# Writing out VectorE's and ScalarE's programs in a four-layer graph-attention kernel

**Trace summary.** One profiled execution on the slowest core, in us unless ns is written; L12 is line 12 of the kernel. 1 busy time (PEld: TensorE's weight loads), 2 busy tenths in 40 slices (PEclk: granted clock), 3 DMA queues, 4 the chain that ended last, 5 costly groups with the idle time before them and its releaser, 6 DMA issues. The chain is left out here.

```text
span 5603.1 us, 91672 instructions
## 1 busy us (share of the span) xinstructions
PE 4907.3 (88%) x24003; PEld 2338.8 (42%) x24113; DVE 4812.3 (86%) x8845; ACT 2005.9 (36%) x2798; POOL 1199.5 (21%) x1368
## 2 busy tenths in 40 slices
PE   2788888888784699999999999699999999999999
PEld 2444444444441334444444443444444454444444
DVE  5999999999997389999988989698888868888888
ACT  2566666666652455555555553100000010000000
POOL 2666667666672000000000000000000000000000
PEclk8999999999997699999999999699999989999999
DMA  6777777777762111111111110122112111121120
GB/s 225 241 250 241 250 245 245 252 249 241 249 228 78 61 38 46 39 47 39 47 47 39 46 45 2 61 76 75 68 68 68 67 61 63 64 88 72 64 88 14
DMA packets 149457, 628.35 MB, mean 112 GB/s; under 512 B 29312, under 2 KB 37888, under 8 KB 91584
## 3 DMA queue, kind: packets, MB, share of 16 engines
q1 hardware_dynamic: 78384, 482.58, 25.5%
q0 software_dynamic: 33744, 73.21, 3.9%
q10 hardware_dynamic: 36864, 67.13, 3.2%
HBM read 551.42 MB, written 75.56 MB: 112 GB/s over the span
## 5 line engine op out<-in xcount | busy, mean ns | idle before, releaser
L1222 PE MATMUL bank<-w,GX 128*128 128x512 f32 x6144 | 2799.3, 601 | 80.5 <-DVE w L1467 59.2
L1222 PEld LDWEIGHTS bank<-w,GX 128*128 128x128 f32 x6144 | 1154.6, 192 | 1449.7 <-issue 1394.6
L1467 DVE SCALAR_TENSOR_TENSOR w<-q,E,m 128x512 f32<-128x512 f32 x2048 | 1460.7, 759 | 216.9 <-issue 93.7
L286 POOL DMA_INDIRECT ring<-x_ext,idx x1051 | 1048.4, 997 | 608.2 <-issue 288.8
L424 PE MATMUL sums<-lone,xs 128*128 128x512 fp8e4 x3000 | 749.6, 387 | 190.5 <-DVE top L517 172.7
L1442 DVE SCALAR_TENSOR_TENSOR u<-theta,E,m 128x512 fp8e4<-128x512 f32 x1024 | 765.7, 749 | 100.4 <-issue 92.1
L1286 ACT ACTIVATE above<-bank,offset 128x512 fp8e4<-128x512 f32 x1024 | 649.5, 684 | 528.9 <-PE bank L1151 525.2
L1453 DVE SCALAR_TENSOR_TENSOR w<-q,E,u 128x512 f32<-128x512 f32 x1024 | 761.1, 745 | 71.9 <-PE bank L1222 71.2
L351 ACT ACTIVATE stage<-tp 128x1024 fp8e4<-128x1024 uint16 x512 | 523.4, 1024 | 628.9 <-PE tp L393 599.8
L517 DVE TENSOR_TENSOR top<-top,sums 128x1024 f32<-128x1024 f32 x484 | 587.1, 1213 | 76.6 <-PE sums L424 76.6
L341 ACT ACTIVATE lone<-first_ps 128x1024 fp8e4<-128x1024 f32 x512 | 521.5, 1019 | 60.9 <-PE first_ps L412 60.2
(11 more groups left out here) (232 smaller groups left out, 3308.8 us busy)
## 6 DMA issues: line engine op xcount, KB each, us to landing
adjb<-in_adj SPq DMA_DIRECT2D x256, 1024.0 KB, 4.9
m<-mask_t SPq DMA_DIRECT2D x192, 1024.0 KB, 4.9
mask_t<-stage ACTq DMA_DIRECT2D x256, 256.0 KB
ring<-x_ext,idx POOLq DMA_INDIRECT x1051
out<-X SPq DMA_DIRECT2D x16, 256.0 KB, 2.3
Wn<-in_L_gnn_W SPq DMA_DIRECT2D x3, 64.0 KB
A<-in_L_gnn_a SPq DMA_DIRECT2D x6, 0.5 KB
x_ext<-top POOLq DMA_DIRECT2D x1, 64.0 KB
```

Source lines behind the costliest of these rows:

```text
L286: pool.indirect_dma_start(ring[:, s, :], None, x_ext, bass.IndirectOffsetOnAxis(ap=idx[:, k, s:s + 1], axis=0)).then_inc(done, 16)
L1222: last = nc.tensor.matmul(acc[b][:, :], GX[:, j, :], w[:, j % WR, :], start=(j == 0), stop=(j == T - 1))
L1467: nc.vector.scalar_tensor_tensor(out=w[:, j % WR, :], in0=q, scalar=E[:, j:j + 1], in1=m[:, b, j, :], op0=ALU.max, op1=ALU.mult).then_inc( ...
```

**Timings so far.**

| | value |
|---|---|
| time, median of 3 (lowest to highest) | 5606.0 us (5599.92 to 5607.53) |
| profiled execution: own time, span | 5605.09 us, 5603.1 us |
| busy over the span | PE 4907.3 us (88%), DVE 4812.3 (86%), ACT 2005.9 (36%), POOL 1199.5 (21%) |
| layer 1, steady stretch 2500 to 3000 us | PE 488.20, DVE 458.42, ACT 270.43 of 500 |
| layer 2, steady stretch 4000 to 4500 us | PE 483.19, DVE 426.31, ACT 26.84 of 500 |
| end of layer 1 and preparation of layer 2, 3550 to 3600 us | PE 23.60, DVE 24.75 of 50 |
| DVE, making one `w` in layers 2 and 3 (L1467) | mean 759 ns |
| layers by time | layer 0 to about 1,700 us; layer 1 to about 3,550; layer 2 to about 4,600; layer 3 to the end |

**Task.**

```python
x = layernorm(x + neighbour_max(x, adj))
# layer 1: att = softmax(where(adj, leaky_relu(s_i + d_j), -1e9)), weights under 1e-4 set to 0
#          h = x @ W ; x = layernorm(x + elu(h + (att * degree) @ h))
# layers 2 and 3, each:
h = x @ W
e = leaky_relu((h @ a1)[:, None] + (h @ a2)[None, :], 0.2)
att = softmax(where(adj > 0, e, -big), axis=1)
x = layernorm(x + elu(att @ h))
```

**Modification.** On DVE and on ACT the loop is replaced by written-out chunks with the chunk number as a constant: 16 on DVE in each layer, 15 and the end on ACT in layer 1, and, by the last ACT line of the diff, 16 on ACT in layers 2 and 3 too. Before, the code held four chunks for each layer (chunk 0, the pair of the loop, chunk 15). Every wait there becomes a wait for a constant: `Count` keeps in Python what `Tally` kept in a register, and the increment of the spare semaphore, which `hold` adds to register waits, falls away. Order, data instructions, buffers and the programs of PE, SP and POOL stay.

```diff
+class Count:
+    def __init__(self, eng, sem, start=0):
+        self.eng, self.sem, self.at, self.n = eng, sem, start, 0
+    def wait(self, n=1):
+        self.at += n
+        if self.at > 0:
+            self.eng.wait_ge(self.sem, self.at)
...
+        def written_out(chunk, end):
+            for c in range(NC):
+                chunk(c, c % 2, c == 0)
+            end(NC - 1, 1)
...
-                above_free = Tally(act, g_used)
+                above_free = Count(act, g_used)
                 act.wait_ge(den_clear, 2)
-                cut_chunk(0, 0, True)
-                with act.Fori(0, NC // 2 - 1) as it:
-                    cut_chunk(it * 2 + 1, 1, False)
-                    cut_chunk(it * 2 + 2, 0, False)
+                for c in range(NC - 1):
+                    cut_chunk(c, c % 2, c == 0)
...
             else:
                 nc.scalar.preload_act_table_set(LN_EXP)
-                chunks(act, chunk, end)
+                written_out(chunk, end)
...
-            w_free = Tally(dve, w_used)
-            post_steps = Tally(dve, post_step)
+            w_free = Count(dve, w_used)
+            post_steps = Count(dve, post_step)
             if cut:
-                u_done = Tally(dve, u_made)
+                u_done = Count(dve, u_made)
...
-            chunks(dve, chunk, end, True)
+            written_out(chunk, end)
```

More of the change, by code:

```diff
@@ L114, in settle, with do, did @@
             self.eng.wait_ge(self.sem, self.base + self.n)
+    def do(self, ins):
+        self.did(ins)
+        self.settle()
+class Count:
[5 more added lines that the diff above has]
+            self.eng.wait_ge(self.sem, self.at)
+    def did(self, ins):
+        self.n += 1
+        ins.then_inc(self.sem, 1)
+    def settle(self):
+        n, self.n = self.n, 0
+        self.wait(n)
     def do(self, ins):
@@ L1428, in weigh, with chunk @@
                     nc.vector.tensor_copy(GX[:, at, F - 1], G[:, at]).then_inc(gx_made, 1)
-            def chunk(c, b, first, last_chunk=False):
+            def chunk(c, b, first):
                 q = qb[:, b, :]
```

**Predicted.** PE was taken to bound all three layers, busy about 97% in steady stretches. The terms 31 + 6 - 7 gave 30 us, with a little for the clock 33 us: 5573 us; no range given, rivals at about 5645 and near 5600.

**After the run.** Run time went down by 1.7%.

| | before | after |
|---|---|---|
| time, median of 8 (lowest to highest) | 5599.33 us (5594.84 to 5607.53) | 5504.72 us (5503.17 to 5514.25) |
| profiled execution: own time, span | 5605.09, 5603.1 us | 5503.54, 5501.8 us |
| granted clock of PE over the span | 0.959 | 0.964 |
| instructions in the span | 91,672 | 79,723 |

The ratio is 0.9831, with a 95% interval of 0.9821 to 0.9842: 95 us faster, where 33 were forecast. The next fence has the groups by line of the kernel after (columns as in the earlier trace rows). L1253 is the product that was L1222, and L1496 the `w` of layers 2 and 3.

The account below looks back on a forecast made before the run.

Parts of the forecast that it names:

- the mechanism that was named first: DVE in layers 2 and 3: the change takes away its jumps, 12 stops without a releaser, 93.7 us in all.
- the slow clock behind PE's gaps: PE after some gaps: the clock falls there, worth "a little", which took the sum from 30 to 33 us.
- the instructions at the waits: DVE's register instructions: removing them gives nothing, since its sequencer hides them behind data instructions of 0.75 us.
- PE's short waits: PE in layers 2 and 3, mostly behind a chunk's finishing work: the other 25 us of 56.6 stay.
- layer 1: PE's waits after DVE's jumps in layer 1: six times about 1 us, 6 us gained.
- PE's waits behind the jumps of layers 2 and 3: PE waiting for `w` after DVE's jumps: twelve waits of about 2.6 us, 31 us gained.
- PE's own jump: PE's remaining jumps in layers 2 and 3, out from behind DVE's wait: 12 times 0.6 or so, 7 us given back.
- The strongest way to the other side: Written-out DVE code fetched late on each chunk: some 28 more waits of 2.6 us replace 12, about 5645 us; no chance given.
- The milder one: Rival: PE's own jump hides as long a stop as DVE's, so time stays near 5600 us; no chance given.

**Why the prediction was wrong.**

The direction and the mechanism that was named first were right: written out, DVE stops no more at the loops' jumps. The size was not, 33 us forecast and 95 measured (5599.33 to 5504.72). Three steps failed: the slow clock behind PE's gaps was put at 3 us and was 22; the instructions at the waits were put at nothing, and with them PE's short waits were to stay, but these went too (21 us); and layer 1 was put at 6 us and gave 14.

The main cause of the measured outcome is DVE's jumps back, six a layer. Written out but with the counted waits still on registers, the kernel took 5524.5 us where the kernel before, beside it, took 5597.3: 73 of the 95 us. Not all of the 73 are the jumps', for 12.7 us of PE's short waits went with the loops too. What the jumps cost was mostly a collision: with every jump kept and only the 1 MB mask loads issued 8 tiles later, so that none was in flight while DVE fetched its instructions, the kernel took 5544.9 us against 5599.9, 55 us less. The load made DVE's stop 7.65 us in place of 4.83, and 8 buffers of `w` carry PE over 5.06 us of it. With a loop body of four chunks for two, and so two jumps a layer in place of six, it took 5537.4; that the remaining jumps became cheaper and the short waits shorter is in this number too.

Term by term, from the profiled executions of before and after:

- PE's waits behind the jumps of layers 2 and 3 were put at 12 times 2.6, 31 us. They were 32.9 us, and went. That term was right.
- The clock got "a little", 3 us. Behind 10 of the 12 such gaps PE fell from 2.4 to 1.2 GHz, for 3.4 us, and twice for 6.8. By windows of 2 us, the clock's loss between the first and last product was 14.9 and 11.0 us in layers 2 and 3 before, and 1.5 and 2.7 after: 22 us. The evidence was in the trace before: in the windows of 2 us behind the jump shown, the granted clock was 0.86, 0.50 and 0.78.
- Layer 1 was put at 6 us, from PE's waits for `w`. It gave 14.3, all of it with the loops (1559.5 us for its products with the register waits kept and with the whole change alike); up to 5 of them may be ACT's. PE's first wait after a jump, 0.56 us, is followed by a row of small ones while DVE catches up, two DVE operations for each product; the distance from jump to jump would have shown it, 199 us where pairs of chunks take 197 after.
- PE's own jump was to give 7 us back, and gave nothing: PE's idle time in layer 2 is 0.1 us in all after, with PE's loop unchanged. The weight load's 0.76 us of "issue" in layer 1, from which the term came, was covered: PE's products before it ran until 2268.08 us, and the load started at 2268.00.
- The register instructions were to give nothing, "since DVE's sequencer hides them", and the 25 us of waits that are not behind jumps were to stay. 21.1 of these were 28 short waits behind the finishing work, and all of them went. The hiding is true between one `w` and the next (0.66 us from start to start before and after), but not in the chain that finishes a chunk, where each operation waits for the one before: from the reciprocal to the minimum it is 1.81 us before and 1.49 after. With DVE's counts put back into registers alone the kernel took 5524.5 us, 20 more than the 5504.7 of the change; with nothing but the spare increment put back behind each counted wait, 5518.5, which is 14 of those 20. The registers brought back 8.4 us of the short waits. The other 12.7 went with the loops, where further waits are on an expression of the loop's variable with an increment behind; no run takes these away alone, so that these waits are the cause is argued and not shown.

A last term nobody had: a product's record lasts 592 ns while products in a row start 430 ns apart, so a gap costs about 0.16 us more than it shows as idle time. For the 40 gaps in layers 2 and 3 that is 6.5 us, an estimate. With it the terms are 32.9 + 22 + 14.3 + 21.1 + 6.5 = 97 us of the 97.4 by which the three layers' products became shorter. ACT's written-out program can't be more than a small part of the gain: with ACT back in its loops the kernel took 5509.5 us, a ratio to before of 0.9832 where the change has 0.9831.

The strongest way to the other side, that four times as much code is fetched late, didn't come about: after, DVE shows no stop for issue before a `w` of layers 2 and 3, and the queue that carries instructions moved 124 packets in place of 265, for the loops had fetched their bodies again on every pass. The milder one, that PE's own jump hides as long a stop, didn't either: PE's idle time in layers 2 and 3 is 0.1 us.

Two things stay open. With the body of four chunks DVE's stops in layer 2 were 5.28 and 4.92 us with a mask load in flight, and one instruction packet had to pass before it resumed where before it was two; why one was enough wasn't tried. And what the register costs without its increment was not run alone.

**What to carry to other kernels.**

Price a jump back of an engine by what flies on the DMA queues at that moment, and by the buffers that cover it: a stop of 4.8 us that the buffers covered cost PE no idle time in layers 2 and 3, one of 7.6 us cost a wait of 2.6 and, behind most, a slow clock of another 1.7 or more. Where a loop has to stay, moving a large load off its end is a one-line change that brought 55 us here, where the whole rewrite brought 95. Extra instructions at a wait are free between independent operations and dear in a chain where each step waits for the last, so look at the chain's gaps before calling them hidden.

**What the runs showed that was not expected.**

- An engine's instruction fetch is held up by a data load: 4.83 us of stop without, 7.65 with 1 MB in flight. Each of the two instruction packets came later, the first 2.7 us after the last `w` in place of 1.3, the second 2.4 us after the first in place of 0.5.
- A gap of 2.59 us in PE's work was followed by 3.4 us at 1.2 GHz, 1.7 us of loss at the jump shown. So it was behind 10 of 12 gaps of 2.5 to 3.1 us, and behind none of the 28 of 0.7 to 0.8 us.
- An increment of a semaphore that nobody waits on, behind every counted wait, costs 14 us (5518.5 against 5504.7). The Trainium skill, page "Vector Engine (DVE) Microarchitecture Reference", section 1.2, says that every DVE instruction goes through the sequencer's full dispatch. That agrees with the chain's 1.70 us with increments and 1.49 without, though no run here looks at the dispatch alone.
